# A metaformer kernel on one core: the weights' transfers move to SP's queue among x's chunks, a weight split is cut in 24 pieces, and the first batch norm goes ahead of the experts' weights

## Chip, cores, metric

One core of a Trainium2 chip. The metric is the device time of one execution in microseconds (us). TensorE is PE, VectorE DVE, ScalarE ACT, GpSimd POOL, SyncE SP. In the profile's rows "ACTq" and "SPq" are the instruction queues of ACT and SP at work on something that is not arithmetic, here the issue of a DMA; "PEld" is a weight load of TensorE.

## The reference, cut to what matters

```python
# x: [32, 128, 32, 32] fp32.  Layer 0: a recurrence over the 1024 positions, then a mixture of experts
xn  = (x - mean_c) / sqrt(var_c + 1e-6)             # over the 128 channels of each position
xn  = batch_norm(xn) * gamma + beta                 # statistics of each channel over all positions
inp = tanhshrink(xn @ w_in.T + b_in)
h_t = tanh(inp_t @ w_ih.T + b_ih + b_hh + h_{t-1} @ w_hh.T)
x   = x + (h @ w_out.T + b_out)
t   = t + moe(layernorm(t), router_w, router_b, expert_w, expert_b)    # the best 2 of 8 experts
# Layer 1: a convolution over each row that takes the row above as carry, then a second recurrence
x   = x + scan_rows(relu(conv9(x_row + carry, kernel) + bias))
t   = t + scan(sigmoid(batch_norm(t @ W.T) + y_{t-1} @ V.T))
```

The first batch norm needs its statistics over all of x before the first step of the first recurrence can run. This makes a **front stage** that reads the whole of x once before the rest begins.

## The kernel before, in words

The kernel is written out engine by engine: each engine has its own program, in a fixed order, and semaphores tie the programs together. Nothing is scheduled by a tool, so the order of the code is the order on the engine.

**Front stage.** x is cut into 64 chunks of 128 channels by 512 positions (256 KB each). They go through a ring of four buffers `XS` (the tile `CI` in rows), which SP refills: `x_chunk` waits until the chunk four earlier was transposed (`tin_ps`) and then issues one DMA. A chunk t passes these stations:

- PE `tokens` (L772): four 128x128 transposes into `bank[t % 4]`;
- DVE `over_channels` (L560 to L570): statistics of each position over its channels into `STX`, `MVX`, and from them the negated mean `MX0` (L569) and the variance `VX` (L570);
- POOL `deviations` (L361, L363): `RX`, the power -1/2 of the variance, and `NX`, minus mean times `RX`;
- ACT `normed` (L462): four activations from the bank into `XT` (the tile `XR` in rows);
- PE `channels` (L781): transposes back, after `tokens` of chunk t + 4;
- ACT `evict` (L468): to its place in `X`, three chunks behind `normed`;
- DVE `over_tokens` (L575): statistics of each channel, six chunks behind `over_channels`.

**The weights** are 25 DMAs in the list `weights` and 4 in `late_weights`. ACT issues them all (L451, L454) before its first activation. Together they have one semaphore, `w_ld`, which is waited for in full: by POOL and DVE after chunk 31, by PE after the last chunk.

**The convolution's weights** lie as they came in the last 1152 columns of `X` (`CWRAW`), which the last three chunks overwrite. After chunk 31 POOL splits them into `CWH` and `CWL` with one copy (L368) and one subtraction (L369) of 128x1152.

**The end of the front stage.** When the last `over_tokens` has run (`norm_done` 64), PE multiplies the experts' weights, the router's and the last layer's by constants (L790 to L792, two of them 128x512 fp32), DVE copies and splits the results (L593 to L601) and only then aggregates the batch norm's statistics (L604); POOL makes the deviation (L353, L354); DVE scales `w_in` (L606 to L609); PE multiplies `w_in` by the shift (L797); DVE adds the bias `ZB` (L611); PE opens two banks with a product of zeros (L803). Then the main loop's first slot begins with L882.

The main loop (260 and some slots) and the second recurrence follow; the change leaves their code as it is.

Of the kernel before, what the change touches and what calls it, by code (L numbers as in the profile page):

```python
# [20 lines left out]
NE = 8  # L21
TAPS, PAD = 9, 4
# [24 lines left out]
def metaformer(nc, x, w_inT, b_in, w_ihT, b_ih, w_hhT, b_hh, w_outT, b_out, gamma0, beta0,  # L47
# [8 lines left out]
    with ctx:  # L56
# [3 lines left out]
        def sem(name):  # L60
            return ctx.enter_context(nc.semaphore(name))
# [97 lines left out]
             "zb_ps", "sh0_ready", "zb_ready", "ys_zero"))  # L159
        eb_zero, quad_ready = sem("eb_zero"), sem("quad_ready")  # L160
        bias_ready, pre_open = sem("bias_ready"), sem("pre_open")
        bias_in = sem("bias_in")
        (xin_ready, z_ps, th_ready, inp_ready, pre_ready, tanh_done, h_sb, o_ps, tc_ready, t1_ps, moe_ps,
         mv1_ready, r1_ready, mx_ready, e_ready, g_ready, gq_ready, gt_sb, acc_ps, acc_sb, comb_done, mv2_ready,
         r2_ready, xlt_ready, t23_ps, xl_sb, cc_ready, conv_ps, y_ready, t3c_ready, t4_ps, mv3_ready, r3_ready,
# [60 lines left out]
            return over  # L226

        CHUNKS = B * L // 512

        def skewed(eng, first, second, lag):  # L230

# [12 lines left out]
        @block.sync  # L244
        def _(sp):
            def x_chunk(k, u, first=False):

                if not first:
                    wait_first(sp, tin_ps, (k - 1) * 4 + u + 1, sp_waits)
                sp.dma_start(XS[:, u, :], x[bass.ds((k & 15) * 2 + u // 2, 1), :, 512 * (u % 2):512 * (u % 2) + 512  # L250
                                            ].rearrange("b c l -> (b c) l")).then_inc(x_ld[u], 16)

            for u in range(4):
                x_chunk(0, u, first=True)
            with sp.Fori(1, 16) as k:
                for u in range(4):
                    x_chunk(k, u)

            def some_row(r):
                return r & (HH - 1)  # L260

            def xr_load(r):

                wait_first(sp, xr_ld, 16 * r, sp_waits)
                sp.dma_start(xr_row(r), x_row(r)).then_inc(xr_ld, 16)

            def xr_row(r):
                return XR[:, bass.ds(r & 1, 1), :].rearrange("p a (b w) -> p (a b) w", b=B)

            def x_row(r):  # L270
                return x[:, :, bass.ds(some_row(r) * WW, WW)].rearrange("b c w -> c b w")

            def row(r, between=None):

                for u in range(PER_ROW):
                    wait_first(sp, lc_sb, PER_ROW * r + u + 1, sp_waits)
                    sp.dma_start(lt_rows[bass.ds(some_row(r), 1), :, u * TOK:(u + 1) * TOK].rearrange("r c n -> (r c) n"),
                                 LC[:, :]).then_inc(spilled, 16)
                    if u == 6 and between:
# [36 lines left out]
            with sp.Fori(0, HH // 4 - 1) as q:
                four_rows(q, 4)
            four_rows(HH // 4 - 1, 2)
            wait_first(sp, stored, 16 * (HH // 4), sp_waits)
# [3 lines left out]
        def _(pool):  # L323
            own = [0]

            def link(ins):
                own[0] += 1
                ins.then_inc(pool_own, 1)
                pool.wait_ge(pool_own, own[0])
# [24 lines left out]
                nc.gpsimd.tensor_tensor(r[:, :], v[:, :], NHALF[:, 0:1], ALU.pow).then_inc(ready, 1)  # L354


            def deviations(k):
                for u in range(4):
                    t = k * 4 + u
                    pool.wait_ge(mvx_ready, t + 1)  # L360
                    nc.gpsimd.tensor_tensor(RX[:, u, :], VX[:, u, :], NHALF[:, :], ALU.pow).then_inc(px1, 1)  # L361
                    pool.wait_ge(px1, t + 1)
                    nc.gpsimd.tensor_tensor(NX[:, u, :], MX0[:, u, :], RX[:, u, :], ALU.mult).then_inc(rx_ready, 1)  # L363

            with pool.Fori(0, CHUNKS // 8) as k:
                deviations(k)
            pool.wait_ge(w_ld, W_LD)
            link(nc.gpsimd.tensor_copy(CWH[:, :], CWRAW))  # L368
            link(nc.gpsimd.tensor_tensor(CWL[:, :], CWRAW, CWH[:, :], ALU.subtract))  # L369
            with pool.Fori(CHUNKS // 8, CHUNKS // 4) as k:  # L370
                deviations(k)

            pool.wait_ge(ewc_sb, 3)
            nc.gpsimd.memset(Y[:, :, :], 0.0).then_inc(ys_zero, 1)
            pool.wait_ge(mv0_ready, 1)
            rstd(R0, V0, MV0, EPS_BN, r0_ready)

# [5 lines left out]

            pool.wait_ge(norm_done, 64)
            gather(0, 0)

            pool.wait_ge(ys_zero, 1)

# [58 lines left out]

        @block.scalar
        def _(act):
            for dst, src in weights:  # L450
                act.dma_start(dst, src).then_inc(w_ld, 16)  # L451
            act.wait_ge(eb_zero, 1)
            for dst, src in late_weights:
                act.dma_start(dst, src).then_inc(w_ld, 16)  # L454


            def normed(t, u):
                act.wait_ge(rx_ready, t + 1)
                if not isinstance(t, int) or t >= 4:
# [88 lines left out]
        def _(dve):  # L548
# [40 lines left out]
            for t in range(CHUNKS - 6, CHUNKS):  # L589
                over_tokens(t)  # L590

            dve.wait_ge(ewc_ps, 1)
            link(nc.vector.tensor_copy(EWH[:, 0:512], bank[0][:, :]))  # L593
            nc.vector.tensor_tensor(EWL[:, 0:512], bank[0][:, :], EWH[:, 0:512], ALU.subtract).then_inc(ewc_sb, 1)
            dve.wait_ge(ewc_ps, 2)
            link(nc.vector.tensor_copy(EWH[:, 512:1024], bank[1][:, :]))
            nc.vector.tensor_tensor(EWL[:, 512:1024], bank[1][:, :], EWH[:, 512:1024], ALU.subtract).then_inc(ewc_sb, 1)
            dve.wait_ge(ewc_ps, 3)
            nc.vector.tensor_copy(RWC, bank[2][:, 0:NE]).then_inc(ewc_sb, 1)
            dve.wait_ge(ewc_ps, 4)  # L600
            nc.vector.tensor_copy(FWT[:, :], bank[3][:, 0:C]).then_inc(ewc_sb, 1)  # L601

            dve.wait_ge(norm_done, 64)
            nc.vector.bn_aggr(MV0[:, :], STAT0[:, :, :].rearrange("p t s -> p (t s)")).then_inc(mv0_ready, 1)  # L604
            dve.wait_ge(r0_ready, 1)
            link(nc.vector.tensor_tensor(SC0[:, :], G0[:, :], R0[:, :], ALU.mult))  # L606
            nc.vector.tensor_scalar(WINS[:, :], WIN[:, :], SC0[:, 0:1], None, ALU.mult)
            link(nc.vector.tensor_tensor(TMP0[:, :], MV0[:, 0:1], SC0[:, :], ALU.mult))
            nc.vector.tensor_tensor(SH0[:, :], B0[:, :], TMP0[:, :], ALU.subtract).then_inc(sh0_ready, 1)  # L609
            dve.wait_ge(zb_ps, 1)  # L610
            nc.vector.tensor_tensor(ZB[:, :], bank[7][:, 0:KI], BIN[:, :], ALU.add).then_inc(zb_ready, 1)  # L611
            dve.wait_ge(consts, 13)
            dve.wait_ge(quad_ready, 1)

# [146 lines left out]
        def _(pe):  # L761
# [25 lines left out]
            pe.wait_ge(w_ld, W_LD)  # L787
            pe.wait_ge(consts, 2)
            for h in range(2):
                mm(bank[h][:, :], CEN[:, :], EWRAW[:, 512 * h:512 * h + 512], start=True, stop=True).then_inc(ewc_ps, 1)  # L790
            mm(bank[2][:, 0:NE], CEN[:, :], RW[:, :], start=True, stop=True).then_inc(ewc_ps, 1)
            nc.tensor.transpose(bank[3][:, 0:C], FW[:, :], IDN).then_inc(ewc_ps, 1)  # L792
            pe.wait_ge(ewc_sb, 4)

            pe.wait_ge(sh0_ready, 1)
            for k in range(KI):
                last = mm(bank[7][:, k:k + 1], WIN[:, k * 128:(k + 1) * 128], SH0[:, 0:1], start=True, stop=True)  # L797
            last.then_inc(zb_ps, 1)
            pe.wait_ge(zb_ready, 1)
            pe.wait_ge(consts, 13)  # L800
            none = H[:, 1, :, :, :].rearrange("p k s b -> p (k s b)")[:, 0:128]
            for t in range(2):
                last = mm(bPRE[t][:, 0:128], none, none, start=True, stop=True)  # L803
            last.then_inc(pre_open, 1)

            def slot(i, s, on, nxt):
                g, o, n = i - 1, i - LAG["moe"], i - LAG["put"]
# [224 lines left out]
```

## Time and profile before

| | |
|---|---|
| median of 3 runs | 3988.31 us (3987.9 to 3989.45) |
| the profiled execution's own time | 3994.38 us |
| its span, first to last instruction | 3992.6 us |
| mean granted clock of TensorE | 0.979 of full speed |
| busy share of the span | PE 96%, DVE 62%, ACT 36%, POOL 34% |
| first instruction of the main loop on PE (L882) | 162.91 us after the span's start |

The front stage is the first 163 us, 4% of the span. The shares of busy time are nearly all the main loop's and say little of the front; for a change there one reads the rows of its own 163 us, with the chain that ended last and the timeline.

### The profile page before, as it was taken

The page shows a single profiled execution, that of the slowest core. Times are in us where ns is not written, and L with a number is a line of the kernel's source. Part 1 is how long each engine was busy: PE and PEld are TensorE (multiplying, and loading weights), DVE is VectorE, ACT ScalarE, POOL GpSimd, SP SyncE. Part 2 cuts the span into 40 slices and gives each one's busy share as a digit, 9 for nine tenths or more (in the row PEclk, how much of TensorE's full clock was granted, in tenths as well). Part 3 has the DMA queues.
Part 4 walks back from the last instruction along what each step waited for, and adds up shares of the span by engine and source line. Part 5 has one row for each costly group of instructions (what it writes and reads, how often), then busy time and mean ns, then how long its engine had stood idle before and what let it go on. Part 6 is the DMA issues. An engine that isn't in the chain of part 4 may idle for free.

```text
span 3992.6 us, 206335 instructions
## 1 busy us (share of the span) xinstructions
PE 3821.2 (96%) x79002; PEld 3249.1 (81%) x79002; DVE 2475.3 (62%) x10709; ACT 1440.4 (36%) x5316; POOL 1350.7 (34%) x3105
## 2 busy tenths in 40 slices
PE   5789999999999999999999999999999869999998
PEld 4578889898989898988888888888888656666665
DVE  7777777777777777777777777777777611111111
ACT  7533333333333333333333333333333212222222
POOL 5324444444444444444444444444444310000000
PEclk8899999999999999999999999999999869999999
DMA  4200000000000000000000000000000001111111
GB/s 156 58 7 12 11 11 11 11 11 11 11 11 11 11 11 11 16 11 11 11 11 11 11 11 11 11 11 11 11 11 11 19 11 47 42 47 42 42 47 53
DMA packets 218883, 87.99 MB, mean 22 GB/s; under 512 B 139952, under 2 KB 205904, under 8 KB 218704
## 3 DMA queue, kind: packets, MB, share of 16 engines
q1 hardware_dynamic: 215168, 83.91, 8.1%
q10 hardware_dynamic: 3664, 3.37, 0.3%
q8 instruction: 35, 0.57, 0.1%
q14 instruction: 16, 0.13, 0.0%
HBM read 53.70 MB, written 33.55 MB: 22 GB/s over the span
## 4 chain that ended last, share of the span: by engine, by line
PE 64%; DVE 17%; issue 10%; POOL 4%; DVEq 2%; ACT 0%; ACTq 0%; POOLq 0%; DMA 0%; SPq 0%
PE bank L829 16%; PE bank L960 7%; PE bank L973 7%; PE bank L817 7%; DVE ACC L652 6%; PE bank L911 6%; PE bank L858 6%; PE bank L904 5%; PE bank L956 4%; POOL R L430 2%; PE bank L882 1%; PE bank L846 1%; PE bank L891 1%; DVE INP L669 1%; DVE H L622 1%
## 5 line engine op out<-in xcount | busy, mean ns | idle before, releaser
L829 PE MATMUL bank<-WHH,H 128*32 128x128 f32 x32768 | 1096.1, 274 | 41.3 <-DVE H L622 41.1
L829 PEld LDWEIGHTS bank<-WHH,H 128*32 128x32 f32 x32768 | 859.4, 110 | 140.0 <-DVE H L622 95.4
L817 PE MATMUL bank<-WIH,INP 128*32 128x128 f32 x16384 | 635.9, 273 | 1.5 <-DVE INP L669 1.5
L973 PEld LDWEIGHTS bank<-Y,VT 128*128 128x128 f32 x2048 | 318.4, 192 | 249.3 <-ACT Y L539 249.3
L652 DVE SCALAR_TENSOR_TENSOR ACC<-bank,GR,ACC 128x128 f32<-128x128 f32 x1792 | 513.8, 334 | 0.8 <-ACT ACC L494 0.3
L817 PEld LDWEIGHTS bank<-WIH,INP 128*32 128x32 f32 x16384 | 469.0, 110 | 2.1 <-DVE INP L669 2.0
L960 PE MATMUL bank<-INP 128*128 128x384 bf16 (+1 forms) x1546 | 462.9, 356 | 0.5 <-DVE ACC L740 0.5
L744 DVE TENSOR_SCALAR bank<-INP,SH 128x512 f32<-128x512 f32 x66 | 49.6, 754 | 625.4 <-ACT Y L539 624.2
L973 PE MATMUL bank<-Y,VT 128*128 128x32 f32 x2048 | 413.2, 284 | 0.9 <-ACT Y L539 0.9
L539 ACT ACTIVATE Y<-bank 128x32 f32<-128x32 f32 x1024 | 201.8, 197 | 524.6 <-PE bank L973 524.6
L511 ACT ACTIVATE EX<-MX 128x1 f32<-128x1 f32 x256 | 75.6, 295 | 825.3 <-DVE MX L701 825.3
L487 ACT ACTIVATE HTOK<-bank 128x128 f32<-128x128 f32 x1024 | 279.5, 273 | 259.2 <-PE bank L829 259.2
L911 PE MATMUL bank<-CCH,CWH 128*128 128x256 f32 x1152 | 352.1, 306 | 15.3 <-DVE LTOK L664 15.3
L911 PE MATMUL bank<-CCH,CWL 128*128 128x256 f32 x1152 | 352.5, 306 | 8.9 <-DVE LTOK L664 8.9
L622 DVE STREAM_TRANSPOSE H<-HTOK 128x128 f32<-128x128 f32 x1024 | 314.1, 307 | 51.5 <-issue 39.7
L911 PE MATMUL bank<-CCL,CWH 128*128 128x256 f32 x1152 | 340.5, 296 | 0.0
L423 POOL TENSOR_SCALAR V<-MV 128x1 f32<-128x1 f32 x256 | 56.6, 221 | 759.0 <-DVE MV L686 759.0
L476 ACT COPY bank<-BG 128x128 f32<-128x128 f32 x1026 | 276.3, 269 | 46.2 <-PE bank L803 13.2
L858 PE MATMUL bank<-H,WOUT 128*32 128x128 f32 x8192 | 270.6, 273 | 0.5 <-ACT LC L527 0.5
L911 PEld LDWEIGHTS bank<-CCH,CWH 128*128 128x128 f32 x1152 | 224.2, 195 | 17.0 <-issue 17.0
L638 DVE SCALAR_TENSOR_TENSOR TC<-bank,BOUT,XR 128x128 f32<-128x128 f32 x256 | 115.4, 451 | 195.7 <-PE bank L858 195.5
L956 PE MATMUL bank<-XR,ACC 128*128 (+1 forms) x1024 | 233.9, 319 | 1.5 <-DVE bank L744 1.0
(143 smaller groups left out, 7281.3 us busy)
## 6 DMA issues: line engine op xcount, KB each, us to landing
CI<-in_x SPq DMA_DIRECT2D x64, 256.0 KB, 2.6
XR<-in_x SPq DMA_DIRECT2D x32, 512.0 KB, 4.6
lt_rows<-LC SPq DMA_DIRECT2D x256, 64.0 KB, 1.6
XR<-lt_rows SPq DMA_DIRECT2D x32, 512.0 KB, 3.3
out<-X SPq DMA_DIRECT2D x8, 2048.0 KB, 8.7
WHH<-in_w_hhT ACTq DMA_DIRECT2D x1, 1024.0 KB
X<-in_conv_w ACTq DMA_DIRECT2D x1, 576.0 KB
WIH<-in_w_ihT ACTq DMA_DIRECT2D x1, 512.0 KB
```

The lines of the kernel that those rows point to most:

```text
L476: nc.scalar.copy(bPRE[t % 2][:, 0:128], BG[:, :]).then_inc(bias_ready, 1)
L487: nc.scalar.activation(HTOK[:, :], bPRE[t % 2][:, 0:128], ACT.Tanh).then_inc(tanh_done, 1)
L539: nc.scalar.activation(YS[:, w, :], bank[w // 16][:, (w % 16) * B:(w % 16 + 1) * B], ACT.Sigmoid).then_inc(y2, 1)
L622: nc.vector.transpose(H[:, 1 - s, :, t, :], HTOK[:, :].rearrange("p (k i) -> p k i", k=KH)).then_inc(h_sb, 1)
L652: ins = nc.vector.scalar_tensor_tensor(acc[:, :], src, GR[:, e:e + 1], acc[:, :], ALU.mult, ALU.add)
L817: mm(pre[B * j:B * j + B, 0:128].rearrange("p (k i) -> p k i", k=KH), INP[:, par, k, t * B:(t + 1) * B], of_group(WIH[:, k, :], j), start= ...
L829: last = mm(bPRE[t % 2][B * j:B * j + B, 0:128].rearrange("p (k i) -> p k i", k=KH), H[:, ph, k, pt, :], of_group(WHH[:, k, :], j), start= ...
L858: last = mm(bM[m, 0:TOK], WOUT[:, k, m], H[:, s, k, :, :].rearrange("p s b -> p (s b)"), start=(k == 0), stop=(k == KH - 1), skip_group_ch ...
L911: last = mm(bC[:, 0:2 * TOK].rearrange("p (b w) -> p b w", w=WW), w4[:, at * C:(at + 1) * C], tok[:, :, at:at + WW], start=(k == 0), stop= ...
L956: mm(bank[h][:, at:at + PIECE * B].rearrange("p (w b) -> p w b", b=B), FWST[:, :], src, start=False, stop=True, skip_group_check=True).the ...
L960: return mm(to[:, 0:cols], ZERO[:, 0:128], ZERO[:, 0:cols], start=True, stop=True)
L973: mm(bank[w // 16][:, (w % 16) * B:(w % 16 + 1) * B], VT[:, :], YS[:, (w - 1) % WW, :], start=False, stop=True, skip_group_check=True).the ...
```

## The change

Four edits, all in the front stage.

1. SP issues the weights: its first 20 refills of the ring are written out, and each of the chunks 4 to 18 is followed by one or two of the 29 DMAs. ACT issues none.
2. POOL splits the convolution's weights in 24 pieces of 48 columns, one behind each of the chunks 32 to 55.
3. On DVE the batch norm's aggregation comes before the experts' weights, whose first copy now stands in the wait for POOL, and whose rest stands behind `SH0` and `ZB`. On PE the zeros' product and the four products of weights stand ahead of L797, in banks 2, 3, 5 and 6 in place of 0 to 3.
4. POOL clears `Y` (128x1024) after it has gathered the first input, and no longer before the deviation.

```diff
+        CW_PIECE = TAPS * C // 24
...
-            with sp.Fori(1, 16) as k:
+            sp.wait_ge(eb_zero, 1)
+            todo = weights + late_weights
+            per_chunk = -(-len(todo) // 20)
+            for t in range(4, 24):
+                x_chunk(t // 4, t % 4)
+                for dst, src in todo[(t - 4) * per_chunk:(t - 3) * per_chunk]:
+                    sp.dma_start(dst, src).then_inc(w_ld, 16)
+            with sp.Fori(6, 16) as k:
...
-            def deviations(k):
+            def deviations(k, split_from=None):
...
+                    if split_from is not None:
+                        piece = t - 4 * split_from
+                        cols = bass.ds(piece * CW_PIECE, CW_PIECE)
+                        raw = XF[:, bass.ds(B * L - TAPS * C + piece * CW_PIECE, CW_PIECE)]
+                        nc.gpsimd.tensor_copy(CWH[:, cols], raw).then_inc(cwh_ready, 1)
+                        wait_first(pool, cwh_ready, piece + 1, pool_waits)
+                        nc.gpsimd.tensor_tensor(CWL[:, cols], raw, CWH[:, cols], ALU.subtract)
...
-            link(nc.gpsimd.tensor_copy(CWH[:, :], CWRAW))
-            link(nc.gpsimd.tensor_tensor(CWL[:, :], CWRAW, CWH[:, :], ALU.subtract))
-            with pool.Fori(CHUNKS // 8, CHUNKS // 4) as k:
+            with pool.Fori(CHUNKS // 8, CHUNKS // 8 + 6) as k:
+                deviations(k, split_from=CHUNKS // 8)
+            with pool.Fori(CHUNKS // 8 + 6, CHUNKS // 4) as k:
...
-            pool.wait_ge(ewc_sb, 3)
-            nc.gpsimd.memset(Y[:, :, :], 0.0).then_inc(ys_zero, 1)
...
             gather(0, 0)
+            pool.wait_ge(ewc_ps, 2)
+            nc.gpsimd.memset(Y[:, :, :], 0.0).then_inc(ys_zero, 1)
...
-            for dst, src in weights:
-                act.dma_start(dst, src).then_inc(w_ld, 16)
-            act.wait_ge(eb_zero, 1)
-            for dst, src in late_weights:
-                act.dma_start(dst, src).then_inc(w_ld, 16)
...
             dve.wait_ge(norm_done, 64)
             nc.vector.bn_aggr(MV0[:, :], STAT0[:, :, :].rearrange("p t s -> p (t s)")).then_inc(mv0_ready, 1)
+            dve.wait_ge(ewc_ps, 1)
+            link(nc.vector.tensor_copy(EWH[:, 0:512], bank[2][:, :]))
             dve.wait_ge(r0_ready, 1)
...
+            nc.vector.tensor_tensor(EWL[:, 0:512], bank[2][:, :], EWH[:, 0:512], ALU.subtract).then_inc(ewc_sb, 1)
             dve.wait_ge(zb_ps, 1)
```

**ACT's queue and SP's, at the program's start.** On ACT before, the 29 issues stand ahead of the first activation (`T3C` holds `w_in`, `Y` the experts' weights, `X` the convolution's):

```order
L451 DMA WHH<-in_w_hhT 128x2048
L451 DMA WIH<-in_w_ihT 128x1024
L451 DMA T3C<-in_w_inT 128x256
L451 DMA WOUT<-in_w_outT 128x512
L451 DMA Y<-in_expert_w 128x1024
...
L454 DMA EB4<-in_expert_b 8x128 x3
L462 ACT_TABLE_LOAD
L462 ACTIVATE XR<-bank0,NX,RX 128x128 [waits rx_ready]
```

On SP in the changed kernel they stand among x's chunks (`CI`):

```order
L251 DMA CI<-in_x 128x512 x4
L251 DMA CI<-in_x 128x512 [waits eb_zero,tin_ps]
L262 DMA WHH<-in_w_hhT 128x2048
L262 DMA WIH<-in_w_ihT 128x1024
L251 DMA CI<-in_x 128x512 [waits tin_ps]
L262 DMA T3C<-in_w_inT 128x256
L262 DMA WOUT<-in_w_outT 128x512
...
L262 DMA X<-in_conv_w 128x1152
L262 DMA FW<-in_ffn_w 128x128
L251 DMA CI<-in_x 128x512 [waits tin_ps]
```

The five large transfers now stand between the chunks 4 and 8 in one queue; ACT's program begins with its table load.

**POOL around chunk 32.** Before, the split stands once, between two loops over chunks:

```order
L363 TENSOR_TENSOR NX<-MX0,RX 128x4 [waits px1]
L365 REGISTER_ALU
L365 COMPARE_AND_BRANCH
L368 CAST CWH<-X 128x1152 [waits w_ld]
L369 TENSOR_TENSOR CWL<-X,CWH 128x1152 [waits pool_own]
L370 UNCONDITIONAL_BRANCH [waits pool_own]
```

In the changed kernel one chunk of the new loop reads (the piece's address comes from a register):

```order
L369 TENSOR_TENSOR RX<-VX,NHALF 128x4 [waits mvx_ready]
L371 TENSOR_TENSOR NX<-MX0,RX 128x4 [waits px1]
L376 ISA
L376 COPY CWH<-X 128x48
L209 REGISTER_ALU
L378 REGISTER_ALU [waits cwh_ready]
L378 TENSOR_TENSOR CWL<-X,CWH 128x48
```

Each of 24 chunks gets two short POOL instructions, with a wait between them, in place of two long ones once.

**PE from the last chunk to the main loop.** Before (`HTOK` holds the centring matrix, `H` zeros):

```order
L790 MATMUL bank0<-Y,HTOK 128x512 [waits consts,w_ld,norm_done]
L790 MATMUL bank1<-Y,HTOK 128x512
L791 MATMUL bank2<-RW,HTOK 128x8
L792 MATMUL bank3<-IDRW,FW 128x128
L797 MATMUL bank7<-SH0,T3C 128x1 [waits sh0_ready,ewc_sb]
L797 MATMUL bank7<-SH0,T3C 128x1
L803 MATMUL bank0<-H 128x128 [waits consts,zb_ready]
L803 MATMUL bank1<-H 128x128
L882 MATMUL bank4<-XIN,WINS 32x128 [waits inp_ready,xin_ready]
```

In the changed kernel:

```order
L797 MATMUL bank2<-Y,HTOK 128x512 [waits consts,w_ld,norm_done]
L797 MATMUL bank3<-Y,HTOK 128x512
L799 MATMUL bank5<-RW,HTOK 128x8
L800 MATMUL bank6<-IDRW,FW 128x128
L804 MATMUL bank0<-H 128x128 [waits consts]
L804 MATMUL bank1<-H 128x128
L809 MATMUL bank7<-SH0,T3C 128x1 [waits sh0_ready]
L809 MATMUL bank7<-SH0,T3C 128x1
L889 MATMUL bank4<-XIN,WINS 32x128 [waits inp_ready,xin_ready,zb_ready]
```

The zeros' product no longer waits for `zb_ready`, and the shift's product no longer for `ewc_sb`; both still stand behind the products of the experts' weights.

## Rows read from the trace of the kernel before

**Rows 1.** Windows: start:end, length, busy us (instructions) of PE, PEld, DVE, ACT, POOL, clock, DMA share, GB/s.
```profile
2.00:16.00 14.00, 4.43 (x16) 2.85 (x16) 5.85 (x40) 0.00 (x0) 7.28 (x25) 1.00 1.02 361
28.00:78.00 50.00, 32.97 (x204) 26.10 (x202) 48.37 (x278) 48.43 (x127) 30.18 (x51) 0.86 0.41 135
151.00:163.00 12.00, 6.54 (x19) 3.90 (x23) 5.97 (x12) 0.00 (x0) 2.43 (x5) 0.50 0.52 82
```

**Rows 2.** Timeline of the first 24 us: start, length, engine, line, instruction.
```profile
0.81 0.42 ACTq L451 DMA_DIRECT2D WHH<-in_w_hhT  x1
...
6.01 1.08 PE L772 MATMUL bank<-IDRW,CI 128*128 128x128 f32 x4 [6.01 <-DMA CI<-in_x]
...
10.04 0.20 POOL L363 TENSOR_TENSOR NX<-MX,RX 128x4 f32<-128x4 f32 x1
...
16.69 1.58 ACTq L454 DMA_DIRECT2D EB<-in_expert_b  x4
...
19.60 5.69 ACT L462 ACTIVATE XR<-bank,NX,RX 128x128 f32<-128x128 f32 x16
...
22.37 0.89 DVE L560 BATCH_NORM_STATS2 STX<-bank 128x6 f32<-128x128 f32 x4 [8.20 <-PE bank L772]
```

**Rows 3.** DMA: a queue's packets, MB, share; issues: count, KB each, us to landing.
```profile
q10 hardware_dynamic: 3664, 3.37, 52.4%
...
CI<-in_x SPq DMA_DIRECT2D x64, 256.0 KB, 2.6
...
out<-X SPq DMA_DIRECT2D x8, 2048.0 KB, 8.7
```

**Rows 4.** Timeline of DVE, 28 to 90 us, at the chunks 8, 32, 33 and 36.
```profile
30.00 0.89 DVE L560 BATCH_NORM_STATS2 STX<-bank 128x6 f32<-128x128 f32 x4
...
77.64 0.17 DVE L569 TENSOR_SCALAR MX<-MVX 128x4 f32<-128x4 f32 x1
...
78.04 0.89 DVE L560 BATCH_NORM_STATS2 STX<-bank 128x6 f32<-128x128 f32 x4
...
79.84 0.55 DVE L569 TENSOR_SCALAR MX<-MVX 128x4 f32<-128x4 f32 x1
...
88.51 0.89 DVE L560 BATCH_NORM_STATS2 STX<-bank 128x6 f32<-128x128 f32 x4 [0.32 <-issue]
```

**Rows 5.** Timeline of POOL, 77 to 84 us.
```profile
77.97 1.03 POOL L361 TENSOR_TENSOR RX<-VX,NHALF 128x4 f32<-128x4 f32 x1 [0.66 <-DVE VX L570]
...
79.23 1.14 POOL L368 CAST CWH<-X 128x1152 fp32r<-128x1152 f32 x1
80.45 2.62 POOL L369 TENSOR_TENSOR CWL<-X,CWH 128x1152 fp32r<-128x1152 f32 x1
```

**Rows 6.** Groups of POOL by form, whole run: count, busy us, mean ns, idle before.
```profile
L420 POOL TENSOR_TENSOR TCL<-TC,TCH 128x128 fp32r<-128x128 f32 x256 | 117.6, 459 | 20.7
L380 POOL COPY XIN<-X 128x128 f32 x246 | 100.3, 408 | 28.5 <-issue 28.4
...
L418 POOL CAST TCH<-TC 128x128 fp32r<-128x128 f32 x256 | 74.4, 290 | 75.1 <-DVE TC L638 75.1
```

**Rows 7.** The chain that ended last, 150 to 164 us: start, length, what.
```profile
151.01 3.80 PE bank L790 x4
...
156.51 1.81 DVE MV L604
...
158.71 0.58 POOL R L354
...
160.52 1.00 PE bank L797 x4
...
161.76 1.22 PE bank L803 x4
162.98 1.06 PE bank L882 x16
```

**Rows 8.** Timeline of PE, 150 to 166 us.
```profile
154.87 0.45 PE L792 MATMUL bank<-IDRW,FW 128*128 128x128 f32 x1
```

More of the change, by code:

```diff
@@ L161, in metaformer @@
         bias_ready, pre_open = sem("bias_ready"), sem("pre_open")
-        bias_in = sem("bias_in")
+        bias_in, cwh_ready = sem("bias_in"), sem("cwh_ready")
         (xin_ready, z_ps, th_ready, inp_ready, pre_ready, tanh_done, h_sb, o_ps, tc_ready, t1_ps, moe_ps,
@@ L590, in _ @@
                 over_tokens(t)
[L592 to L601, printed above, removed]
             dve.wait_ge(norm_done, 64)
             nc.vector.bn_aggr(MV0[:, :], STAT0[:, :, :].rearrange("p t s -> p (t s)")).then_inc(mv0_ready, 1)
+            dve.wait_ge(ewc_ps, 1)
+            link(nc.vector.tensor_copy(EWH[:, 0:512], bank[2][:, :]))
             dve.wait_ge(r0_ready, 1)
@@ L609, in _ @@
             nc.vector.tensor_tensor(SH0[:, :], B0[:, :], TMP0[:, :], ALU.subtract).then_inc(sh0_ready, 1)
+            nc.vector.tensor_tensor(EWL[:, 0:512], bank[2][:, :], EWH[:, 0:512], ALU.subtract).then_inc(ewc_sb, 1)
             dve.wait_ge(zb_ps, 1)
             nc.vector.tensor_tensor(ZB[:, :], bank[7][:, 0:KI], BIN[:, :], ALU.add).then_inc(zb_ready, 1)
+            dve.wait_ge(ewc_ps, 2)
+            link(nc.vector.tensor_copy(EWH[:, 512:1024], bank[3][:, :]))
+            nc.vector.tensor_tensor(EWL[:, 512:1024], bank[3][:, :], EWH[:, 512:1024], ALU.subtract).then_inc(ewc_sb, 1)
+            dve.wait_ge(ewc_ps, 3)
+            nc.vector.tensor_copy(RWC, bank[5][:, 0:NE]).then_inc(ewc_sb, 1)
+            dve.wait_ge(ewc_ps, 4)
+            nc.vector.tensor_copy(FWT[:, :], bank[6][:, 0:C]).then_inc(ewc_sb, 1)
             dve.wait_ge(consts, 13)
@@ L789, in _ @@
             for h in range(2):
[L790 to L793, printed above, removed]
+                mm(bank[2 + h][:, :], CEN[:, :], EWRAW[:, 512 * h:512 * h + 512], start=True, stop=True
+                   ).then_inc(ewc_ps, 1)
+            mm(bank[5][:, 0:NE], CEN[:, :], RW[:, :], start=True, stop=True).then_inc(ewc_ps, 1)
+            nc.tensor.transpose(bank[6][:, 0:C], FW[:, :], IDN).then_inc(ewc_ps, 1)
+            pe.wait_ge(consts, 13)
+            none = H[:, 1, :, :, :].rearrange("p k s b -> p (k s b)")[:, 0:128]
+            for t in range(2):
+                last = mm(bPRE[t][:, 0:128], none, none, start=True, stop=True)
+            last.then_inc(pre_open, 1)
             pe.wait_ge(sh0_ready, 1)
@@ L799, in _ @@
             pe.wait_ge(zb_ready, 1)
[L800 to L804, printed above, removed]
             def slot(i, s, on, nxt):
```

## Prediction

> **What bounds the kernel now.** The change touches the first 163 us alone, so I read that stretch and not the shares of the whole run. I went through the chain that ended last, then the timeline of its three weak places, then windows for rates.
>
> In the middle of the stage, 28 to 78 us, DVE and ACT are each busy for 48.4 of 50 us, PE for 33 and POOL for 30 [rows 1]. A chunk costs DVE (78.04 - 30.00) / 24 = 2.00 us, from chunk 8 to chunk 32 [rows 4]. Edits that leave DVE's and ACT's work per chunk alone cannot quicken this pace; they can only remove places where the pace breaks. There are three.
>
> *The start.* The first transposes run at 6.01, and the first mean and deviation are there at 10.04 + 0.20 = 10.24. Yet the first activation stands at 19.60: ACT issues DMAs from 0.81 to 16.69 + 1.58 = 18.27 and then loads its table [rows 2]. PE needs that activation for chunk 4, and so DVE reaches chunk 4 only at 22.37.
>
> *Chunk 32.* POOL copies and subtracts for 1.14 and 2.62 us [rows 5]. DVE takes 88.51 - 78.04 = 10.47 us for the next four chunks instead of 8.0 [rows 4].
>
> *The end.* From the last chunk, 151.01, to the main loop's first product, 162.98, one thing follows another: products of weights, DVE's copies, aggregation, deviation, shift, zeros [rows 7]. That is 11.97 us, in which PE is busy for little over half, at half clock (0.50, 1.2 GHz) [rows 1].
>
> **The change part by part.**
>
> *Start, without the queue.* An x chunk lands 2.6 us after its issue (the median of 64) [rows 3]. The first is issued at 0.81, as the first weight is [rows 2], and no weight runs beside it now: 3.4 in place of 6.01. From its transposes to its deviation took 10.24 - 6.01 = 4.2 us, so ACT can begin at 7.6, its table long loaded. That is 12.0 us before 19.60, and chunk 4 would reach DVE 12.0 us earlier. This is the upper bound.
>
> *Start, with the queue.* The weights now stand in SP's queue among x's chunks: between the chunks 4 and 8 lie WHH, WIH, w_in, WOUT, the experts', the router's, the convolution's and the last layer's weights. By the shapes of the order this is 1.049 + 0.524 + 0.131 + 0.262 + 0.524 + 0.004 + 0.590 + 0.066 = 3.15 MB of the 3.37 MB that ACT's queue moved [rows 3]. With the four chunks 5 to 8, at 0.262 MB each, 4.20 MB must pass after chunk 4. Chunk 4 is issued when chunk 0 is transposed, 3.4 + 1.1 = 4.5, and lands at 7.1. The 16 DMA engines moved 361 GB/s from 2 to 16 us, at a share of 1.02, so they were full [rows 1]: 4.20 / 0.361 = 11.6 us, and chunk 8 lands at 18.7. After its transposes (1.1) DVE reads it at 19.8, against 30.00: 10.2 us earlier. Behind it one chunk each 0.73 us can land, and DVE wants one each 2.0, so DVE sets the pace again from there. By the same sum the chunks 5 to 7 land at 12.2, 14.0 and 16.2, so DVE is through with them by then.
>
> The trace has no stretch in which one queue alone fills the engines. The nearest row is a 2048 KB store on SP's queue that takes 8.7 us, 241 GB/s with its latency in it [rows 3]. At that rate chunk 8 lands at 7.1 + 17.4 = 24.5, and the gain is 4.4 us. I take **10**, with 4.4 and 12 as ends: the full engines are the same 16, and loads of 2 to 8 KB rows are what they were full of.
>
> What else the move costs: SP issues three DMAs in place of one per chunk. On ACT 29 issues took 17.5 us, 0.6 each [rows 2], so three take 1.8 of a chunk's 2.0 us. The ring is four chunks deep, so a slow group is absorbed. Nobody waits for a weight before chunk 32.
>
> A page speaks against this part. The Trainium skill, "DMA: Bandwidth & Descriptors", section "Issuing engines are not separate DMA queues", says that DMAs of all issuing engines share 16 engines and that spreading them saves only the sequencer's time, usually small beside the transfer. By that alone the start would gain about nothing. The trace disagrees on "small": the 17.5 us are longer than 5.47 MB (these weights and the first eight chunks) need at 361 GB/s, 15.2.
>
> *Chunk 32.* The dent of 10.47 - 8.0 = 2.5 us goes. In its place 24 chunks get a piece each. A copy of 128 columns takes 0.290 [rows 6] and one of 1152 takes 1.14 [rows 5], so 48 take about 0.22; a subtraction takes 0.459 and 2.62, so 48 take 0.29. Between copy and subtraction lay 0.08 (79.23 + 1.14 to 80.45). The copy can start where the long one did, 79.23 - 77.97 = 1.26 after the power's start [rows 5]. So a piece occupies POOL until 1.26 + 0.22 + 0.08 + 0.29 = 1.85 after it, inside 2.00: the pace need not change.
>
> But DVE's L569 is caught. Undisturbed it takes 0.17; beside the long copy, 79.23 to 80.37, it started at 79.84 and ended at 80.39 [rows 4, 5]. L569 comes 77.97 - 77.64 = 0.33 before POOL's next power, 1.67 after the last one [rows 4, 5], and the subtraction would lie at 1.56 to 1.85. So DVE, the bound engine, may lose up to 0.2 us in each of 24 chunks, 4.8 us; if the phases shift so that they miss each other, nothing. I take half, 2.4, so that this edit comes to **0**, from a loss of 2.3 to a gain of 2.5.
>
> The Trainium skill, "SBUF — State Buffer", section "Who interferes with whom", gives the rule: GpSimd and VectorE share a pair of ports, which a `tensor_scalar` can claim, and the one that issues second is blocked for the other's whole instruction. The 0.55 for 0.17 agrees. By that rule the loss stands in every chunk where they meet, so the edit would lose 2.3.
>
> *End.* Aggregation no longer waits for the weights' copies. From 151.01 two strands run. PE: products of weights to 154.87 + 0.45 = 155.32 [rows 8], zeros 1.22, the shift's product 1.00 [rows 7]: 157.5. Then `ZB` on DVE, 161.76 - 161.52 = 0.24 [rows 7], and L882 starts at 157.8. DVE and POOL: aggregation 1.81; to the deviation's end 159.29 - 158.32 = 0.97; from there to the shift's product 160.52 - 159.29 = 1.23 [rows 7]. That is 4.0 us, 155.0, while PE is free for the shift's product only at 155.32 + 1.22 = 156.5. The copy now ahead of `SC0` is one of the instructions that DVE ran from 154.81 to 156.51 (a first pair ran beside PE) and stands in the wait for POOL; 1.5 us of it on top would still be in time. PE decides. So the main loop begins at 157.8 rather than 162.98: **5.1 us**. DVE's other copies, at most the same 1.70 us, lie behind `ZB` and in front of the first `INP`; L882 (1.06) and ACT's two activations lie there anyway and hide them. If L882 alone hid them, they would add 1.70 - 1.06 = 0.6. The clearing of `Y` leaves the chain and lies behind POOL's first gather, where PE is at work.
>
> *Sum.* 10 + 0 + 5.1 = 15.1 us. The profiled execution took 3994.4, 6.1 over the median; taken from it, 3979.3, and from the median **3973.2 us**. The main loop and the second recurrence start earlier and have the same work, so the whole gain stays. I call a difference under 0.2%, 8 us, no change.
>
> **The rivals.**
>
> *One queue carries less.* The start gains 4.4 and the pieces lose 2.3: 7.2 in all, 3981. For it: no row of a full single queue. Against: the same 16 engines. Chance 0.06; within 0.2%.
>
> *The start gives nothing* (the page's rule: transfers bind, not issue): 5.1 alone, 3983. For it: the engines are full to 16 us [rows 1]. Against: DVE reads chunk 4 at 22.37, long after 3.37 + 8 x 0.262 = 5.47 MB had room to land. 0.02.
>
> *More than forecast.* The start gains 12 and the pieces are hidden: 12 + 2.5 + 5.1 = 19.6, 3969. Or PE, busy without a gap from 151 on, gets full clock before the main loop begins, and the 6.5 us of its strand shrink by up to half: 3970. For it: the half clock at 151 to 163 came with a half-idle PE [rows 1]. 0.15.
>
> *Slower: POOL becomes the bound.* An operation whose address comes from a register may wait for its registers. If a piece makes POOL's chunk longer than 2.00 by d, the stage loses 24 d against a gain of 15.1 + 2.4 = 17.5; it decides from d = 0.73, and for 8 us slower d = 1.06: 3996. A piece would then take 1.8 us where I count 0.6. Against: gathers with such an address waited 28.4 us in 246 for issue, 0.12 each [rows 6]. 0.04; of smaller d, some 0.02 more ends within 0.2%.
>
> **How the numbers follow.** The forecast itself, 3968 to 3979, has the rest, 0.71. The range 3967 to 3980.5 leaves out the slow single queue, the rule and POOL's rival, some 0.14, and a little of the larger gains. Faster by over 0.2% (below 3980.3): 0.86. Within it: 0.10. Slower: 0.04.
>
> **What would show it.** ACT's first activation near 7.6; chunk 4 on DVE near 10.4 and chunk 8 near 20; waits for x's landing at the chunks 5 to 8 and not later. Between the chunks 32 and 56 a pace of 2.0 to 2.2 us, with L569 longer than 0.17 where it meets a subtraction. L889 6.8 us after the last chunk, with the zeros and the shift's product back to back behind the weights' products. I am wrong if chunk 8 comes after 25, if POOL's chunk exceeds 2.2, or if the main loop loses what the front gained.

## The result and the profile after

The changed kernel took 3964.28 us (median of 6 runs, 3960.41 to 3965.52) against 3990.01 beside it (6 runs, 3987.9 to 3995.99): ratio 0.9929 [0.9919, 0.9939], 25.7 us. The forecast was 15.1 us and 3973.2, range 3967 to 3980.5. It is faster, as said, and by more than the range allows.

The two profiled executions lie further apart, 3994.38 and 3960.41: before's stands 4 us over its median, after's is the lowest of its six. So I count marks inside the spans, each from the span's start:

| mark | before | after | gained so far | forecast |
|---|---|---|---|---|
| chunk 8 on DVE [rows 4] | 30.00 | 20.16 | 9.84 | 10.2, taken as 10 |
| chunk 32 on DVE [rows 4] | 78.04 | 68.23 | 9.81 | 10 |
| chunk 56 on DVE | 129.09 | 117.12 | 11.97 | 10 |
| main loop's first product | 162.91 | 143.97 | 18.94 | 15.1 |
| last batch norm's aggregate, the main loop's end | 3241.96 | 3214.96 | 27.00 | 15.1 |

The front gained 3.8 us more than forecast, and the main loop, forecast to stay as it was, 8.1: 3079.05 to 3070.99 us.

**The start.** The timeline of after, first 24 us, and DVE's rows at the chunks 32 and 56, which answer to [rows 2, 4]:

```profile
6.22 0.36 SPq L251 DMA_DIRECT2D CI<-in_x  x1
...
7.91 6.24 ACT L470 ACTIVATE XR<-bank,NX,RX 128x128 f32<-128x128 f32 x16 [5.83 <-POOL NX L371]
...
11.15 0.88 DVE L568 BATCH_NORM_STATS2 STX<-bank 128x6 f32<-128x128 f32 x4
...
12.91 1.11 PE L779 MATMUL bank<-IDRW,CI 128*128 128x128 f32 x4 [1.41 <-DMA CI<-in_x]
...
19.21 0.91 PE L779 MATMUL bank<-IDRW,CI 128*128 128x128 f32 x4 [1.43 <-DMA CI<-in_x]
...
20.16 0.89 DVE L568 BATCH_NORM_STATS2 STX<-bank 128x6 f32<-128x128 f32 x4
...
68.23 0.89 DVE L568 BATCH_NORM_STATS2 STX<-bank 128x6 f32<-128x128 f32 x4
...
117.12 0.89 DVE L568 BATCH_NORM_STATS2 STX<-bank 128x6 f32<-128x128 f32 x4 [0.25 <-issue]
```

ACT waits for POOL's first deviation, no longer for its own issues: 7.91 in place of 19.60. Chunk 4 is on DVE at 11.15 (22.37). Now PE waits for x: chunk 5 was issued at 6.22 and arrives at 12.91, 6.7 us later where 2.6 is usual [rows 3]. Weights stand in front of it; e5 below, where they do not, shows no such wait. The window of the first stage (columns as in [rows 1]) has 335 GB/s:

```profile
2.00:16.00 14.00, 8.94 (x39) 7.56 (x40) 8.64 (x60) 7.96 (x23) 8.50 (x27) 1.00 0.94 335
```

**The pieces.** POOL's groups by form, 60 to 130 us of after (count, busy us, mean ns, idle before), with DVE's L577, which was L569; then the timeline of one piece, answering to [rows 5], and the two rows of an earlier one that met:

```profile
L378 POOL TENSOR_TENSOR CWL<-X,CWH x24 | 6.9, 287 | 6.0 <-POOL CWH L376 6.0
L577 DVE TENSOR_SCALAR MX<-MVX 128x4 f32<-128x4 f32 x34 | 5.9, 174 | 1.2
```
```profile
88.07 0.23 POOL L376 CAST CWH<-X  x1
88.41 0.17 DVE L577 TENSOR_SCALAR MX<-MVX 128x4 f32<-128x4 f32 x1
...
88.55 0.29 POOL L378 TENSOR_TENSOR CWL<-X,CWH  x1 [0.25 <-POOL CWH L376]
```
```profile
78.19 0.29 POOL L378 TENSOR_TENSOR CWL<-X,CWH  x1 [0.25 <-POOL CWH L376]
78.20 0.30 DVE L577 TENSOR_SCALAR MX<-MVX 128x4 f32<-128x4 f32 x1
```

Copy and subtraction cost what was forecast (0.23 and 0.29 for 0.22 and 0.29), but 0.25 us of waiting lie between them, not 0.08. L577 mostly falls into that gap: at 88.41 to 88.58 it overlaps the subtraction by 0.03 us. In 23 of the 24 pieces it overlaps the subtraction by 0.08 us at most and takes its usual 0.17. Once, at 78.20, it runs beside the whole subtraction and takes 0.30; this one instruction brings the mean to 174 ns from 170.

**The end.** The chain of waits of after, 136 to 152 us, and windows around it (columns as in [rows 1]), which answer to [rows 7, 1]:

```profile
139.03 3.61 PE bank L797 x4
...
142.93 0.45 PE bank L804 x4
143.38 0.35 PE bank L809 x4
...
143.75 0.16 DVE ZB L611
143.91 0.61 DVE EWH L613
...
145.45 0.62 DVE INP L676 x2
```
```profile
139.00:141.00 2.00, 1.97 (x3) 0.94 (x4) 1.89 (x1) 0.00 (x0) 0.01 (x1) 0.50 1.17 184
141.00:143.00 2.00, 2.00 (x9) 1.10 (x8) 1.63 (x6) 0.00 (x0) 1.43 (x4) 0.66 0.25 39
143.00:145.00 2.00, 1.36 (x24) 1.01 (x22) 1.71 (x4) 0.79 (x4) 1.25 (x3) 1.00 0.99 158
```

Weights' products, zeros (L804), shift's product (L809) and `ZB` follow each other without a gap, and PE decides. The clock is at 0.50 (1.2 GHz) to begin with and is at 1.00 (2.4 GHz) in the window of the zeros and the shift's product; ahead of its rise PE was busy for 1.97 of 2.00 us.

This rise does not come in every execution. In e7 below, whose code is the same here, PE works through the same products and the clock stays at 0.50. Its chain from the weights' products (L802 there) to the zeros (L809) and the shift's product (L814), and a window:

```profile
139.80 3.78 PE bank L802 x4
...
144.11 0.85 PE bank L809 x4
144.97 0.66 PE bank L814 x4
```
```profile
144.00:146.00 2.00, 1.75 (x13) 1.66 (x16) 0.61 (x3) 0.47 (x2) 0.98 (x2) 0.50 1.18 187
```

From the start of the last group of statistics to the first product it takes 14.43 us in before, 7.47 in after, 7.97 in after's second profile (e10) and 8.59 in e7.

**The main loop.** The extra 8 us have one place. ACT's timeline at two neighbouring slots, its copies to `X` and to `CI`, with POOL's sum on `CI`, which stands in every second slot and waits for ACT's second copy. Before:

```profile
2064.28 0.39 ACT L515 COPY X<-bank 128x128 f32 x1
2064.70 0.40 ACT L517 COPY CI<-bank 128x128 f32 x1
...
2076.08 0.39 ACT L515 COPY X<-bank 128x128 f32 x1 [0.43 <-PE bank L938]
2076.58 0.40 ACT L517 COPY CI<-bank 128x128 f32 x1
...
2077.87 0.73 POOL L402 TENSOR_TENSOR CI<-CI,Y  x1 [2.10 <-ACT CI L517]
```

After:

```profile
2040.48 0.39 ACT L523 COPY X<-bank 128x128 f32 x1 [0.19 <-PE bank L945]
2040.98 0.40 ACT L525 COPY CI<-bank 128x128 f32 x1
...
2052.22 0.40 ACT L523 COPY X<-bank 128x128 f32 x1 [0.43 <-PE bank L945]
2052.65 0.40 ACT L525 COPY CI<-bank 128x128 f32 x1
...
2053.95 0.73 POOL L417 TENSOR_TENSOR CI<-CI,Y  x1 [2.02 <-ACT CI L525]
```

From start to start the two copies lie 0.42 or 0.43 us apart in one slot and 0.50 in the other. In before the 0.50 stands in the slot where POOL waits (2076.08 to 2076.58), in after in the other. POOL starts 0.9 us after the second copy's end in both. Eight slots take 93.75 us in before and 93.50 in after, all through the loop; 3071 / 93.5 = 32.8 times 0.25 are the 8.2 us. ACT's instructions in the loop are the same in both kernels. What differs ahead of the loop: ACT has 29 issues fewer, POOL and SP have more instructions, DVE and PE another order, and the engines may stand differently to each other when the loop begins.

### The profile page after: what moved, and what is told of

Its sections match the earlier page's. It is cut to its first block, busy times and chain, and to the rows that moved or that the text cites. A ratio compares the mean times of both kernels' runs of the same rounds, so it can differ in the third digit from the quotient of the medians.

```text
span 3958.7 us, 206342 instructions
## 1 busy us (share of the span) xinstructions
PE 3809.4 (96%) x78936; PEld 3239.6 (82%) x79002; DVE 2464.3 (62%) x10709; ACT 1448.7 (37%) x5316; POOL 1361.5 (34%) x3151
## 4 chain that ended last, share of the span: by engine, by line
PE 65%; DVE 18%; issue 10%; POOL 4%; DVEq 2%; ACT 0%; DMA 0%; POOLq 0%; ACTq 0%; SPq 0%
PE bank L836 16%; PE bank L980 7%; PE bank L967 7%; PE bank L824 7%; DVE ACC L659 6%; PE bank L918 6%; PE bank L865 6%; PE bank L911 5%; PE bank L963 4%; POOL R L445 2%; PE bank L853 1%; PE bank L889 1%; DVE H L629 1%; PE bank L898 1%; DVE INP L676 1%
## 5 line engine op out<-in xcount | busy, mean ns | idle before, releaser
L967 PE MATMUL bank<-INP 128*128 128x384 bf16 (+1 forms) x1480 | 443.3, 350 | 4.4 <-DVE ACC L747 0.9
```

The source lines that it names most:

```text
L967: return mm(to[:, 0:cols], ZERO[:, 0:128], ZERO[:, 0:cols], start=True, stop=True)
```

## The experiments

Three theories for the main loop: the distance goes with the place of ACT's loop in its program (A), with POOL's (B), or with the state in which the front hands over to the loop (C). The runs in one table; "awaited" and "other" are the distances of ACT's two copies in the slot where POOL waits and in the other, "loop" runs from the main loop's first product to the last aggregate's start. Distances are read near 2050 us and hold to 0.01 us through the loop; "8 slots" is the loop's mean.

| kernel | ratio to before | chunk 8 | first product | awaited / other | 8 slots | loop |
|---|---|---|---|---|---|---|
| before | | 30.00 | 162.91 | 0.50 / 0.42 | 93.75 | 3079.1 |
| after | 0.9929 [0.9919, 0.9939] | 20.16 | 143.97 | 0.43 / 0.50 | 93.50 | 3071.0 |
| e1_start | 0.9958 [0.9941, 0.9974] | 20.09 | 153.07 | 0.43 / 0.50 | 93.51 | 3071.6 |
| e2_pieces | 0.9994 [0.9984, 1.0004] | | 160.88 | 0.49 / 0.43 | 93.79 | 3081.7 |
| e3_end | 0.9992 [0.9982, 1.0001] | | 156.33 | 0.49 / 0.43 | 93.73 | 3077.5 |
| e4_act_pad | 0.9957 [0.994, 0.9973] | 21.3 | 145.81 | 0.50 / 0.42 | 93.73 | 3077.8 |
| e5_late | 0.9927 [0.991, 0.9944] | 18.64 | 142.85 | 0.43 / 0.49 | 93.45 | 3069.0 |
| e6_flood | one run, 3970.40 us | 28.66 | 153.15 | 0.43 / 0.50 | 93.51 | 3071.9 |
| e7_pad7 | one run, 3964.30 us | | 145.86 | 0.43 / 0.43 | 93.45 | 3071.5 |
| e8_pad14 | one run, 3966.72 us | | 143.72 | 0.43 / 0.43 | 93.51 | 3070.6 |
| e9_before_pad7 | 0.9982 [0.9972, 0.9991] | 30.55 | 163.43 | 0.43 / 0.42 | 93.50 | 3071.4 |
| e10_after | 0.9931 [0.9917, 0.9944] | | 144.31 | 0.43 / 0.49 | 93.50 | 3070.6 |
| e11_late | 0.9929 [0.9915, 0.9942] | 18.59 | 142.44 | 0.43 / 0.50 | 93.44 | 3068.7 |

**e1_start**: before with edit 1 alone.

```diff
+            for t in range(4, 24):
+                x_chunk(t // 4, t % 4)
+                for dst, src in todo[(t - 4) * per_chunk:(t - 3) * per_chunk]:
+                    sp.dma_start(dst, src).then_inc(w_ld, 16)
...
         def _(act):
-            for dst, src in weights:
-                act.dma_start(dst, src).then_inc(w_ld, 16)
```

> The kernel before with the first edit alone: SP issues the weights, ACT issues none. All theories: chunk 8 reaches DVE near 20.2 in place of 30.0, and the front stage ends 9.8 us earlier. They part in the main loop, which took 93.75 us for 8 slots before and 93.50 in the changed kernel, though none of its code was touched. Theory A (ACT's program is 29 instructions shorter, so its loop lies elsewhere in memory, and its copy into CI is issued sooner): 93.50 for 8 slots, the whole kernel some 18 us faster than before. Theory B (POOL's longer program moves POOL's loop): 93.75, some 10 us faster. Theory C (the way in which the front hands over sets the loop's rhythm): 93.75, since the end of the front is as before.

3970.12 us. The start's gain stands alone: 9.84 us at the first product. The loop is 7.5 us shorter too, though POOL's and DVE's code is that of before; B falls, and the front's end is the old one.

**e2_pieces**: before with edit 2 alone.

```diff
+                        nc.gpsimd.tensor_copy(CWH[:, cols], raw).then_inc(cwh_ready, 1)
...
-            link(nc.gpsimd.tensor_copy(CWH[:, :], CWRAW))
```

> The kernel before with the second edit alone: POOL splits the convolution's weights in 24 pieces. All theories: from chunk 32 to chunk 56 DVE needs 48.9 us in place of 51.05. Theory A (ACT's code position): the loop keeps 93.75 us for 8 slots, the whole is 2 us faster, within the noise. Theory B (POOL's code position): 93.50, some 10 us faster. Theory C (handover): 93.75.

The chunks 32 to 56 take 48.90 us (51.05 before, 48.89 after): the pieces gain 2.15. The loop keeps the long distance; its 3985.58 us alone can't be told from before's 3988.05.

**e3_end**: before with edits 3 and 4 alone (PE's part is left out here).

```diff
-            nc.gpsimd.memset(Y[:, :, :], 0.0).then_inc(ys_zero, 1)
...
             gather(0, 0)
+            pool.wait_ge(ewc_ps, 2)
+            nc.gpsimd.memset(Y[:, :, :], 0.0).then_inc(ys_zero, 1)
...
-            link(nc.vector.tensor_copy(EWH[:, 0:512], bank[0][:, :]))
...
             nc.vector.bn_aggr(MV0[:, :], STAT0[:, :, :].rearrange("p t s -> p (t s)")).then_inc(mv0_ready, 1)
+            dve.wait_ge(ewc_ps, 1)
+            link(nc.vector.tensor_copy(EWH[:, 0:512], bank[2][:, :]))
```

> The kernel before with the last two edits alone: the batch norm ahead of the experts' weights, Y cleared later. If PE's clock rises as in the changed kernel, the main loop's first product stands 5.0 us after the last chunk's statistics, against 11.9 before; if PE stays at 1.2 GHz, 6.8 (the forecast). Theory A and B (code position of ACT or POOL): 93.75 us for 8 slots, since both programs keep their length but for a reordering; some 5 to 7 us faster. Theory C (handover): 93.50, some 12 to 14 us faster.

From the start of the last group of statistics to the first product it takes 7.58 us, against 14.43 in before and 7.47 in after: 6.85 gained. The medians, 3984.41 us for 3988.05, hold 3.6 of it, and their ratio's interval just includes 1. The loop keeps the long distance, though POOL's and DVE's code ahead of it changed.

**e4_act_pad**: the changed kernel, with 29 small copies at the head of ACT's program, as many as it had issues.

```diff
+            act.wait_ge(consts, 1)
+            for i in range(29):
+                nc.scalar.copy(PAD_T[:, i:i + 1], IDN[:, i:i + 1])
             def normed(t, u):
```

> The changed kernel with 29 copies of 128x1 put at the start of ACT's program, where ACT waits for the first chunk anyway. Nothing is left out. The front should end as in the changed kernel, within 0.5 us. Theory A (ACT's code position): 8 slots take 93.75 us again or at least not 93.50, the whole is up to 8 us slower than the changed kernel. Theories B and C: 93.50, as the changed kernel.

The long distance is back. ACT's timeline in the slot where POOL waits:

```profile
2058.54 0.39 ACT L528 COPY X<-bank 128x128 f32 x1 [0.43 <-PE bank L950]
2059.04 0.40 ACT L530 COPY CI<-bank 128x128 f32 x1
...
2060.33 0.73 POOL L418 TENSOR_TENSOR CI<-CI,Y  x1 [2.09 <-ACT CI L530]
...
2063.19 0.57 POOL L431 TENSOR_TENSOR R<-V,NHALF 128x1 f32<-128x1 f32 x1
...
2063.79 0.41 DVE L676 TENSOR_SCALAR LTOK<-bank,MV,R 128x128 f32<-128x128 f32 x1
```

(The last two rows are read under e7.) The loop takes 3077.8 us, though all four edits are in. Beside e10, the changed kernel profiled again, the loop takes 7.2 us more. The first product comes 1.5 us later, not within the 0.5 expected; after and e10, one kernel, differ there by 0.3.

**e7_pad7 and e8_pad14**: the same with 7 and with 14 copies.

```diff
-            for i in range(29):
+            for i in range(7):
```

(14 in the other.)

> The changed kernel with 7 copies of 128x1 at the start of ACT's program, in the wait for the first chunk. Theory A says that a delay of 0.07 us in ACT's loop belongs to a place in memory: with 29 instructions more it lies between the two copies of the slot in which POOL waits for the second (0.50 from start to start, 93.75 us for 8 slots), with none more in the other slot (0.43, 93.50). With 7 more it should lie on some other pair of instructions or stay, and the 8 slots take 93.5 or 93.75 as the gap in the awaited slot is 0.43 or 0.50, nothing between. If the pads themselves slow the loop (more instructions before it, of whatever number), 8 slots take more than 93.5 with a gap of 0.43.

> As with 7 copies, with 14: the gap in the awaited slot decides, 93.5 us for 8 slots with 0.43 and 93.75 with 0.50. If the delay moved with the number of instructions ahead in a simple way, it would be halfway between the two slots here and cost nothing, or fall on a third pair.

Both have the short distance where POOL waits. e7 hands over at 145.86, e4 at 145.81: the same moment but for 0.05 us, and 6.3 us between the loops. And the six profiles with ACT's program of after (after, e1, e5, e6, e10, e11) hand over anywhere from 142.44 to 153.15 and have one pair of distances; the three with that of before (before, e2, e3), 156.33 to 162.91, have the other. C falls.

e4 and e7 differ in 22 copies on ACT alone, so their traces also show how the 0.07 us gets through. The same slot in e7:

```profile
2053.60 0.39 ACT L528 COPY X<-bank 128x128 f32 x1 [0.43 <-PE bank L950]
2054.03 0.40 ACT L530 COPY CI<-bank 128x128 f32 x1
...
2055.32 0.73 POOL L418 TENSOR_TENSOR CI<-CI,Y  x1 [2.03 <-ACT CI L530]
...
2058.18 0.57 POOL L431 TENSOR_TENSOR R<-V,NHALF 128x1 f32<-128x1 f32 x1
...
2058.78 0.41 DVE L676 TENSOR_SCALAR LTOK<-bank,MV,R 128x128 f32<-128x128 f32 x1
```

Counted from the first copy's start, POOL's sum comes at 1.79 in e4 and 1.72 in e7, POOL's `R`, five instructions on, at 4.65 and 4.58, DVE's `LTOK`, which waits for `R`, at 5.25 and 5.18. What DVE does ahead of `LTOK` stands at the same place in both; from `LTOK` on DVE is 0.07 later, `INP` first, and by the end of the second slot so are the other engines. Two slots take 23.43 us in e4 and 23.36 in e7. In the other slot POOL has no sum on `CI`: there the 0.07 of after, beside e7, delays the second copy and ACT's next one and nothing else.

**e9_before_pad7**: before with 7 such copies on ACT behind its issues, and nothing else but the tensor that they write (which e4, e7 and e8 have too).

```diff
                 act.dma_start(dst, src).then_inc(w_ld, 16)
 
+            act.wait_ge(consts, 1)
+            for i in range(7):
+                nc.scalar.copy(PAD_T[:, i:i + 1], IDN[:, i:i + 1])
```

> The kernel before with nothing changed but 7 copies of 128x1 added to ACT's program behind its 29 issues, so ACT's first activation comes 0.7 us later. Theory A (the place of ACT's loop in memory): the delay of 0.07 us leaves the awaited pair of copies in this place as in others, the gap is 0.43 and 8 slots take 93.5 us; the whole is some 6 to 7 us faster than before though it has more to do. If the place happens to be as bad as that of the kernel before, the gap is 0.50 and the whole is 0.7 us slower. Rival (what shortened the loop was the shorter program, or the 29 issues no longer in front of it): 93.75 and 0.7 us slower, and a gap of 0.50 here, too, cannot be told from a bad place.

3981.12 us (10 runs) against 3989.01 (15): 7.9 us faster by work that is added. The front is 0.5 us later, the loop 7.6 shorter:

```profile
2060.32 0.40 ACT L520 COPY X<-bank 128x128 f32 x1 [0.20 <-PE bank L943]
2060.74 0.40 ACT L522 COPY CI<-bank 128x128 f32 x1
...
2072.05 0.40 ACT L520 COPY X<-bank 128x128 f32 x1 [0.42 <-PE bank L943]
2072.48 0.40 ACT L522 COPY CI<-bank 128x128 f32 x1
...
2073.78 0.73 POOL L403 TENSOR_TENSOR CI<-CI,Y  x1 [2.03 <-ACT CI L522]
```

This is ACT's timeline with the distances 0.42 and 0.43. In all 13 traces the loop is 3069 to 3072 us where the awaited distance is 0.43, and 3077 to 3082 where it is 0.49 or 0.50.

**e6_flood**: the changed kernel, with all 29 weights issued behind chunk 4, ahead of chunk 5.

```diff
-                for dst, src in todo[(t - 4) * per_chunk:(t - 3) * per_chunk]:
+                for dst, src in (todo if t == 4 else []):
```

> The changed kernel with all 29 transfers issued behind chunk 4. Queue theory (SP's queue serves its transfers in order): chunk 5 waits for 3.37 MB at 335 to 361 GB/s and for 29 issues of 0.43 us, 12.5 us: it reaches DVE at 18 to 20 us in place of 14.1, chunk 8 near 24 to 26 in place of 20.2, and the front is 4 to 6 us longer than the changed kernel's. Rival (transfers of one queue share the engines, so a chunk lands soon whatever stands ahead of it): chunk 5 near 14 to 15 as in the changed kernel.

Nearly all of the start's gain is lost: chunk 8 at 28.66, 1.3 us before the old kernel. It was to be 18 to 20 for chunk 5, and came to 22.7. The timeline:

```profile
17.43 1.37 SPq L261 DMA_DIRECT2D EB<-in_expert_b  x4
18.92 4.19 SPq L251 DMA_DIRECT2D CI<-in_x  x5
...
21.57 1.11 PE L778 MATMUL bank<-IDRW,CI 128*128 128x128 f32 x4 [10.17 <-DMA CI<-in_x]
```

SP issued weights from 5.09 to 18.80. Chunk 5, issued at 18.92, landed 2.65 us later, as if alone. So here the issuing took the time and not the bytes, of which 3.37 MB at after's 335 GB/s would need 10.1. In the changed kernel it is the other way round: issue at 6.22, landing 6.7 us later. The run does not tell whether a queue lands its transfers in order: the bytes had room to land before chunk 5 was issued.

**e5_late and e11_late**: the changed kernel with the large weights issued later, behind the chunks 8 to 13, and the small ones two a chunk from 14 on.

```diff
-                for dst, src in todo[(t - 4) * per_chunk:(t - 3) * per_chunk]:
+            big = {8: [0], 9: [1], 10: [2, 3], 11: [4], 12: [6], 13: [7, 8]}
+            for t in range(4, 28):
+                for i in big.get(t, rest[(t - 14) * 2:(t - 13) * 2] if t >= 14 else []):
```

> The changed kernel with the weights issued later: WHH behind chunk 8, WIH behind 9, w_in and WOUT behind 10, the experts' behind 11, the convolution's behind 12, the small ones behind 13 to 24. Queue theory (a chunk waits behind the weights that stand ahead of it in SP's queue; the ring's four chunks of slack cover a weight once the pace is set): no wait for x's landing at the chunks 5 to 8, chunk 8 on DVE near 18.5 us in place of 20.2, the front 1.5 us shorter. Rival (the chunks 5 to 8 are paced by ACT and PE and only seem to wait for x): 20.2 as before. Both: 93.50 us for 8 slots, since ACT's program is that of the changed kernel. Whole: 0 to 2 us faster than the changed kernel, inside its noise.

> The changed kernel with the weights issued later, again, with more rounds: 1.5 us faster than the changed kernel by its front stage (chunk 8 on DVE at 18.6 rather than 20.2), which a median can just miss.

**e10_after**: the changed kernel once more, on the chip of e11 and e9.

> The changed kernel as it is, beside the version with later weights on the same chip: 24 to 27 us faster than before.

No chunk waits for its landing at 5 to 8 any more, chunk 8 comes 1.5 us earlier than in after, and the first product 1.1 to 1.9 us. The loops of e5 and e11 are also some 2 us shorter (93.45 and 93.44 for 93.50), with ACT's program and the distances of after; no run here shows why. The medians beside each other are 3959.20 (e11) and 3962.38 (e10), but their ratios' intervals overlap almost wholly: a better version by its trace, not one that the time tells apart.

## Why the prediction was right in its direction and short in its size

**The start** held: 10 forecast, 9.84 measured, and by the mechanism named. From 2 to 16 us the engines moved 335 GB/s where I had taken 361, and PE has chunk 8 at 19.21; at the 241 of the lower bound it would have been 24.5. After's second profile (e10) has chunk 8 on DVE at 20.08. In e6 29 issues held one queue for 13.7 us, longer than their bytes needed. The Trainium skill, "DMA: Bandwidth & Descriptors", section "Issuing engines are not separate DMA queues", calls that time usually small; these runs do not agree.

**The pieces** were mis-sized: 0 forecast as half of a stall, 2.16 measured, near the upper bound of 2.5. The two durations were right, the wait between them was 0.25 and not 0.08. With 0.08 the subtraction of 88.55 would have started at 88.38, ahead of L577; with 0.25 L577 is all but through. So the loss that I put at up to 0.2 us in each of 24 chunks came once, with 0.13 us. The prediction had allowed that the two miss each other, but for no reason that it gave. By the rule of the Trainium skill, "SBUF — State Buffer", section "Who interferes with whom", the edit would have lost 2.3 if they had met in every chunk. The one full meeting, 0.30 for 0.17, agrees with the rule; the short overlaps, at 0.17, show no loss.

**The end** was mis-sized: 5.1 forecast, 6.96 measured. Order and bound were right, PE decides. But I took the durations of before, at half clock and with a wait ahead of each. In after the weights' products took 3.90 (4.31 before), the zeros 0.45 (1.22), the shift's product 0.35 (1.00): 1.83 of the 1.86 us. Not all of this is the clock. In e7, at 0.50 throughout, the weights' products took 4.31 as forecast, but the zeros 0.86 and the shift's product 0.66, and the end gained 5.84. So some 0.7 us come with products that follow each other without a gap, and the other 1.1 with the clock, which rises in some executions and not in others. The clock stood among the rivals, under "More than forecast"; the gap did not. DVE's late copies, thought hidden behind L889 and two activations, end about when those do; the chain runs through them, 0.2 us at most.

**The step that failed** is: "The main loop and the second recurrence start earlier and have the same work, so the whole gain stays." The work is the same, its pace is not. Taking 29 instructions from ACT's program moved its loop, and a distance of two copies went from 0.50 to 0.43 us in the slot where POOL waits: 8.1 us, more than either of the two mis-sized terms. e1, e3, e4, e7 and e9 show that it goes with ACT's instructions ahead of the loop, and not with POOL, DVE or the handover; e4 beside e7 shows how it gets from the copy through POOL to DVE and so into every second slot. The prediction had looked at what the loop does and not at where it stands. Why the place of a loop in a program sets such a distance (how its instructions are fetched, say) was not tried and stays open.

**The tail** is no part of the change. From the last aggregate to the span's end it is 750.7 us in before and 743.7 in after, but 750.6 in e8 and 745.2 in e10, two kernels with the changed code. Windows of 40 us, from 8 us behind the aggregate on, of before and after:

```profile
3250.00:3290.00 40.00, 39.02 (x176) 31.96 (x177) 4.01 (x5) 8.18 (x36) 0.00 (x0) 0.55 0.04 14
```
```profile
3223.00:3263.00 40.00, 38.70 (x218) 27.85 (x222) 4.02 (x5) 10.18 (x46) 0.00 (x0) 0.81 0.04 14
```

With the clock at 0.55 PE does 176 products there, at 0.81 it does 218; e8, with the changed code, has 0.55 and 177. Behind that stretch the paces are equal. So 18.9 + 8.1 = 27.0 us is the change by marks, 25.7 by medians, and the 34.0 between the two profiled executions hold 7.0 of this tail.

## What to carry to other kernels

Move issues off an engine when its first real work waits for them, and then watch the queue that they land in, by issue time as well as by bytes. Where instructions are added or removed ahead of a long loop, compare the loop's own pace in both traces before the gain is put down to the edit; a run with a few idle instructions added to the old kernel tells the two apart. Where an edit fills an engine's gaps, cost what follows at both clock levels, and do not carry over a duration that was measured behind a wait.

## What the runs showed that I had not expected

Seven idle copies on ACT made a kernel 7.9 us faster, ratio 0.9982 [0.9972, 0.9991]. The distance between the same two copies of the same loop was 0.42 to 0.43 or 0.49 to 0.50 us by the number of instructions ahead of the loop, each slot of the pair for itself: 0.50/0.42, 0.43/0.50 and 0.43/0.43 all occurred. Only the slot in which POOL waits pays for it. POOL's wait for its own copy ahead of the subtraction took 0.25 us in the pieces, whose addresses come from registers, and 0.08 in before [rows 5].
